# A two-layer graph network on one core: the hand-overs of the attention pass moved to later steps, relation products in bfloat16, window numbers loaded in pairs

### What is the reference?

```python
enh = x + 0.1 * query_emb
Q, K, V = (enh @ Wq + bq), (enh @ Wk + bk), (enh @ Wv + bv)     # N x 4 heads x 64
mod_k = K[src] + 0.2 * rel_w[edge_relations][:, None, :]
scores = einsum('ehd,ehd->eh', Q[dst], mod_k) / 8
ex = exp(scores - segment_max(scores, dst)[dst])
w = ex / segment_sum(ex, dst)[dst]
agg = segment_sum(w[:, :, None] * V[src], dst)
```

### What does the change do?

The pieces of the chain on TensorE each move one step later, and so do the turns of the one-hots; the sums move from 16 to 17 steps after the scores and the adds from 17 to 18. Within a TensorE step the order becomes relations, queries of the same group, turns of the group before, chain piece, sums. Two copies of the chain go from ScalarE to VectorE (the exponential stays with ScalarE). The number of the window comes from a table with two numbers packed in one integer, read every second step. The relation table is split in three bfloat16 parts whose sum is the float32 value, and each relation product is three bfloat16 matmuls in place of one in float32.

```diff
-WEIGH_LAG, SUM_LAG, ADD_LAG = BATCH + 5, BATCH + 6, BATCH + 7
+TURN_LAG, WEIGH_LAG, SUM_LAG, ADD_LAG = 1, BATCH + 5, BATCH + 7, BATCH + 8
...
-    CHAIN = 31
+    CHAIN = 33
...
-        rel_fifth = sb("rel_fifth", [RELS, HD], F32)
+        rel_rest = sb("rel_rest", [RELS, HD], F32)
+        rel3 = sb("rel3", [RELS, 3, HD], BF16)
...
-        hot_r = sb("hot_r", [RELS, SL, GE], F32)
+        hot_r = sb("hot_r", [RELS, SL, GE], BF16)
...
+                pair = []
 
                 def queries(r, b):
                     g, h = RING * r + b, b % SL
-                    win = pe.value_load(t.dst_win[0:1, bass.ds(g, 1)], min_val=0, max_val=NW - 1)
+                    if b % 2 == 0:
+                        pair[:] = [pe.value_load(t.dst_pair[0:1, bass.ds(RING // 2 * r + b // 2, 1)], min_val=0, max_val=NW * NW - 1)]
+                    win = pair[0] // NW if b % 2 == 0 else pair[0] % NW
                     query = t.table[:, bass.ds(win, 1), 0:D].rearrange("p a m -> p (a m)")
-                    pe.wait_ge(s.hots, g + 1)
                     wait_count(pe, s.multiplied, g - 1)
                     for q in range(TPG):
                         last = mm(ps_q[b % 2][:, q, :], hot_t[:, h, q * P:(q + 1) * P], query, start=True, stop=True)
@@ -1135,10 +1140,15 @@
 
                 def relations(r, b):
                     g, h = RING * r + b, b % SL
+                    pe.wait_ge(s.hots, g + 1)
                     wait_count(pe, s.with_rel, g - 1)
                     for q in range(TPG):
-                        last = mm(ps_r[b % 2][:, q, :], hot_r[:, h, q * P:(q + 1) * P], rel_fifth[:, :], start=True, stop=True)
+                        for part in range(3):
+                            last = mm(ps_r[b % 2][:, q, :], hot_r[:, h, q * P:(q + 1) * P], rel3[:, part, :], start=part == 0, stop=part == 2)
                     last.then_inc(s.rel_ready, 1)
+
+                def edges_by_node(r, b, lag):
+                    g, h = RING * r + b - lag, (b - lag) % SL
                     wait_count(pe, s.hot_kept, g)
                     for q in range(TPG):
                         last = turn(ps_h[:, q, :], hot_t[:, h, q * P:(q + 1) * P], t.ident[:, :])
@@ -1155,41 +1165,35 @@
                 def step(r, b):
                     if live(r, b, 0):
                         relations(r, b)
-                    if live(r, b, SUM_LAG):
-                        sums(r, b, SUM_LAG)
-                    if live(r, b, -1):
-                        queries(r if b < RING - 1 else r + 1, (b + 1) % RING)
-                    at0 = chain_of(r, b, 0)
-                    if at0:
-                        k = at0[0]
+                        queries(r, b)
+                    if live(r, b, TURN_LAG):
+                        edges_by_node(r, b, TURN_LAG)
+                    if chain_of(r, b, 1):
+                        k = chain_of(r, b, 1)[0]
                         pe.wait_ge(s.chain, CHAIN * k + 2)
-                        wait_count(pe, s.factored, k)
                         turn(ps_c[0:ROWS, 0:P], masked[:, :, :].rearrange("p h n -> p (h n)"), t.ident[:, :])
                         turn(ps_c[0:ROWS, P:2 * P], key4[:, :, :].rearrange("p h n -> p (h n)"), t.ident[:, :]).then_inc(s.rows_turned, 1)
-                    at1 = chain_of(r, b, 1)
-                    if at1:
-                        k = at1[0]
-                        pe.wait_ge(s.chain, CHAIN * k + 6)
-                        pe.wait_ge(s.keys_kept, k + 1)
+                    if chain_of(r, b, 2):
+                        k = chain_of(r, b, 2)[0]
+                        pe.wait_ge(s.chain, CHAIN * k + 7)
                         one = t.ident[0:ROWS, 0:ROWS]
                         mm(ps_c[0:1, 0:ROWS], top[:, 0:1], one, start=True, stop=True)
                         mm(ps_c[0:1, ROWS:2 * ROWS], top[:, P - 1:P], one, start=True, stop=True)
                         mm(ps_c[0:1, 2 * ROWS:3 * ROWS], key_row[:, 0:1], one, start=True, stop=True)
                         mm(ps_c[0:1, 3 * ROWS:4 * ROWS], key_row[:, P - 1:P], one, start=True, stop=True).then_inc(s.ends_out, 1)
-                    at2 = chain_of(r, b, 2)
-                    if at2:
-                        k = at2[0]
-                        pe.wait_ge(s.chain, CHAIN * k + 21)
+                    if chain_of(r, b, 3):
+                        k = chain_of(r, b, 3)[0]
+                        pe.wait_ge(s.chain, CHAIN * k + 22)
                         for side in range(2):
                             mm(ps_c[0:ROWS, 320 + side:321 + side], carry[:, side, :, :].rearrange("p h n -> p (h n)"), t.ones[0:1, 0:1],
                                start=True, stop=True)
                         mm(ps_c[:, 324:324 + HEADS], lane_row[:, :], down[:, :], start=True, stop=True).then_inc(s.carried, 1)
-                    at3 = chain_of(r, b, 3)
-                    if at3:
-                        k = at3[0]
-                        pe.wait_ge(s.chain, CHAIN * k + 28)
+                    if chain_of(r, b, 4):
+                        k = chain_of(r, b, 4)[0]
+                        pe.wait_ge(s.chain, CHAIN * k + 30)
                         turn(ps_c[:, 400:400 + ROWS], top[:, :], t.ident[0:ROWS, 0:ROWS]).then_inc(s.maxed, 1)
-                queries(0, 0)
+                    if live(r, b, SUM_LAG):
+                        sums(r, b, SUM_LAG)
                 pipeline(pe, step)
 
             @block.scalar
@@ -1204,28 +1208,19 @@
                     last.then_inc(s.scaled, 1)
 
                 def step(r, b):
-                    at1 = chain_of(r, b, 1)
-                    if at1:
-                        act.wait_ge(s.rows_turned, at1[0] + 1)
-                        nc.scalar.activation(key_row[:, :], ps_c[0:ROWS, P:2 * P], ACT.Copy).then_inc(s.keys_kept, 1)
-                    at3 = chain_of(r, b, 3)
-                    if at3:
-                        k = at3[0]
-                        act.wait_ge(s.carried, k + 1)
-                        wait_count(act, s.chain, CHAIN * k)
-                        nc.scalar.activation(factor[:, :], ps_c[:, 324:324 + HEADS], ACT.Exp, scale=float(HD) ** -0.5).then_inc(s.factored, 1)
+                    if chain_of(r, b, 5):
+                        k, _, slot = chain_of(r, b, 5)
+                        act.wait_ge(s.chain, CHAIN * k + 31)
+                        nc.scalar.activation(kv[:, slot:slot + BATCH, :, WT:SLOTW].rearrange("p g q h -> p (g q) h"),
+                                             shifted[:, :, :].rearrange("p h n -> p n h"), ACT.Exp, scale=float(HD) ** -0.5).then_inc(s.weighed, 1)
+                        nc.scalar.activation(factor[:, :], down_lane[:, :], ACT.Exp, scale=float(HD) ** -0.5).then_inc(s.factored, 1)
                     if live(r, b, WEIGH_LAG):
                         scale(r, b, WEIGH_LAG)
-                    if live(r, b, 0):
-                        act.wait_ge(s.turned, RING * r + b + 1)
-                        act.wait_ge(s.with_rel, RING * r + b + 1)
-                        nc.scalar.activation(kv[:, b, :, 0:P], ps_h[:, :, :], ACT.Copy).then_inc(s.hot_kept, 1)
-                    at4 = chain_of(r, b, 4)
-                    if at4:
-                        k, _, slot = at4
-                        act.wait_ge(s.chain, CHAIN * k + 29)
-                        nc.scalar.activation(kv[:, slot:slot + BATCH, :, WT:SLOTW].rearrange("p g q h -> p (g q) h"),
-                                             shifted[:, :, :].rearrange("p h n -> p n h"), ACT.Exp, scale=float(HD) ** -0.5).then_inc(s.weighed, 1)
+                    if live(r, b, TURN_LAG):
+                        g, slot = RING * r + b - TURN_LAG, (b - TURN_LAG) % RING
+                        act.wait_ge(s.turned, g + 1)
+                        act.wait_ge(s.with_rel, g + 1)
+                        nc.scalar.activation(kv[:, slot, :, 0:P], ps_h[:, :, :], ACT.Copy).then_inc(s.hot_kept, 1)
                 pipeline(act, step)
 
...
-                ts(rel_fifth[:, :], rel[:, :], 0.2, None, ALU.mult).then_inc(s.rel_made, 1)
+                ts(rel[:, :], rel[:, :], 0.2, None, ALU.mult).then_inc(s.rel_made, 1)
+                dve.wait_ge(s.rel_made, 1)
+                v.tensor_copy(rel3[:, 0, :], rel[:, :]).then_inc(s.rel_made, 1)
+                dve.wait_ge(s.rel_made, 2)
+                tt(rel_rest[:, :], rel[:, :], rel3[:, 0, :], ALU.subtract).then_inc(s.rel_made, 1)
+                dve.wait_ge(s.rel_made, 3)
+                v.tensor_copy(rel3[:, 1, :], rel_rest[:, :]).then_inc(s.rel_made, 1)
+                dve.wait_ge(s.rel_made, 4)
+                tt(rel3[:, 2, :], rel_rest[:, :], rel3[:, 1, :], ALU.subtract).then_inc(s.rel_made, 1)
...
+                pair = []
+
                 def add_group(r, b, lag):
                     g, slot = RING * r + b - lag, (b - lag) % RING
-                    win = dve.value_load(t.dst_win[0:1, bass.ds(g, 1)], min_val=0, max_val=NW - 1)
+                    if b % 2 == 0:
```

(45 more changed lines are left out.)

### What did one profiled run look like?

The page is one execution under the profiler, slowest core; times in us unless marked ns, Lnnn a source line. Parts: engine busy times, 40 slices in busy tenths (PEclk is TensorE's granted clock), DMA queues, the critical chain, the costliest instruction groups (busy, mean ns, idle before and its releaser), DMA issues. The chain is left out here.

```text
span 2306.5 us, 48115 instructions
## 1 busy us (share of the span) xinstructions
PE 1861.3 (81%) x7418; PEld 1315.1 (57%) x7419; DVE 1689.3 (73%) x4853; ACT 1231.4 (53%) x4740; POOL 1157.9 (50%) x1660
## 2 busy tenths in 40 slices
PE   7689887887888709997877888887888888888586
PEld 5467666665665507665435665665665666566343
DVE  1994477777776729999707787888888888888467
ACT  2123587666776709997220455554555555555610
POOL 1000377777777759997006244444444444444072
PEclk8768899888888959999995788888798888888855
DMA  3034366555555419996237355565565555658321
GB/s 99 6 108 154 86 171 166 154 155 153 146 150 147 122 54 269 269 270 186 68 103 215 98 161 143 142 159 144 135 162 143 148 153 143 157 154 128 82 74 44
DMA packets 331370, 324.21 MB, mean 141 GB/s; under 512 B 96936, under 2 KB 290342, under 8 KB 331134
## 3 DMA queue, kind: packets, MB, share of 16 engines
q1 hardware_dynamic: 274942, 154.06, 27.1%
q0 software_dynamic: 56320, 169.13, 24.5%
HBM read 241.72 MB, written 87.98 MB: 143 GB/s over the span
## 5 line engine op out<-in xcount | busy, mean ns | idle before, releaser
L1116 POOL DMA_INDIRECT layer_edges_kv<-keys_and_values,layer_edges_at x440 | 419.4, 953 | 620.0 <-PE layer_edges_ps_s L1152 405.9
L674 POOL DMA_INDIRECT rows_by_src<-layer_edges_row,layer_edges_at x440 | 435.3, 989 | 223.5 <-issue 219.2
L1203 ACT ACTIVATE layer_edges_kv<-layer_edges_kv 128x64 f32<-128x64 f32 x1760 | 440.7, 336 | 1.1
L632 PE MATMUL layer_edges_ps_f<-all_table,layer_edges_hot 128*128 x880 | 282.7, 449 | 49.2 <-ACT layer_edges_row L659 47.9
L1152 PE MATMUL layer_edges_ps_s<-layer_edges_kv 128*128 128x264 f32 x880 | 278.4, 445 | 40.4 <-DVE all_acc L1279 31.0
L1133 PE MATMUL layer_edges_ps_q<-all_table,layer_edges_hot_t 128*128 x880 | 289.0, 460 | 20.8 <-DVE layer_edges_hot_r L1255 20.5
L764 PE MATMUL layer_sum_ps<-layer_sum_rhs,layer_sum_hot 128*128 128x260 f32 x880 | 220.8, 409 | 57.7 <-POOL layer_sum_rhs L732 57.7
L1222 ACT ACTIVATE layer_edges_kv<-layer_edges_ps_h 128x256 f32<-128x256 f32 x220 | 84.1, 382 | 335.7 <-DVE layer_edges_prod L1260 335.2
L625 PE MATMUL layer_edges_ps_a<-all_table,layer_edges_hot 128*128 128x100 f32 x880 | 213.9, 379 | 51.0 <-DVE layer_edges_terms L562 39.6
L1133 PEld LDWEIGHTS layer_edges_ps_q<-all_table,layer_edges_hot_t 128*128 128x128 f32 x880 | 195.3, 232 | 85.3 <-issue 51.2
L632 PEld LDWEIGHTS layer_edges_ps_f<-all_table,layer_edges_hot 128*128 128x128 f32 x880 | 176.8, 219 | 107.6 <-issue 85.3
(11 more groups left out here) (275 smaller groups left out, 3110.0 us busy)
## 6 DMA issues: line engine op xcount, KB each, us to landing
layer_sum_rin<-rows_by_src SPq DMA_DIRECT2D x220, 264.0 KB, 3.2
layer_edges_wide<-edge_rows SPq DMA_DIRECT2D x220, 128.0 KB
layer_edges_wide<-edge_rows SPq DMA_DIRECT2D x220, 64.0 KB
rows_by_src<-prepare_neutral SPq DMA_DIRECT2D x50, 264.0 KB
rows_by_src<-layer_edges_row,layer_edges_at POOLq DMA_INDIRECT x440
layer_edges_kv<-keys_and_values,layer_edges_at POOLq DMA_INDIRECT x440, 3.6
layer_edges_wide<-edge_rows SPq DMA_DIRECT2D x220, 32.0 KB
layer_edges_edge<-edge_records SPq DMA_DIRECT2D x220, 8.0 KB
```

The lines of the kernel that those rows point to most:

```text
L632: last = nc.tensor.matmul(ps_f[b % 2][:, q, 0:HEADS * FH], hot[:, b, 1, q * P:(q + 1) * P], feats, start=True, stop=True)
L674: pool.indirect_dma_start(t.rows_dram, bass.IndirectOffsetOnAxis(ap=at[:, b, q:q + 1], axis=0), row[:, b, q, :], None, bounds_check=NROWS - 1,
L1116: pool.indirect_dma_start(kv[:, b, q, 0:KVROW], None, t.both_dram, bass.IndirectOffsetOnAxis(ap=at[:, b // BATCH, b % BATCH * TPG + q:b % ...
L1203: last = nc.scalar.activation(v, v, ACT.Copy, scale=kv[:, slot, q, WT + h:WT + h + 1])
```

### What were the times without the change?

| what | value |
|---|---|
| median time, three runs | 2311.01 us |
| time of the profiled execution | 2308.21 us |
| its span | 2306.5 us |
| PE busy | 1861.3 us (81%) |
| DVE busy | 1689.3 us (73%) |
| ACT busy | 1231.4 us (53%) |
| POOL busy | 1157.9 us (50%) |
| mean granted TensorE clock | 0.837 of full speed |

### Did it help?

Change in run time: -3.5%.

The kernel after took 2228.45 us (median of four runs, 2222.13 to 2230.36) against 2312.62 us before (four runs). The ratio is 0.9647, with a 95% interval of 0.9616 to 0.9678: 84 us less. The profiled execution took 2228.63 us, its span is 2226.8 us, and the mean granted clock is 0.851 (0.837 before).

What follows compares the result with a forecast made beforehand. VectorE was taken as nearest to the bound, left idle when TensorE is held or slowed. Half its idle time, 75 us, less 9 us of copies gives 66; with shorter slow steps 71 us, so 2240 us, range 2175 to 2298.

Steps and rivals of the forecast that it cites:

- VectorE's idle time as the reserve: In the pass, VectorE idles about 0.69 us a group; half of that, 0.34 us times 220 groups, 75 us, should go.
- 9 us of copies: On VectorE, two added copies a batch, about 0.4 us together, were to cost 9 us in 22 batches.
- the pairs: Ahead of VectorE's add, paired window numbers were to take up to half of 54.8 us of issue time, less unpacking.
- The change gives TensorE a step of lead over VectorE at every hand-over: At hand-overs in the pass, TensorE was to gain one step of lead, ending waits at the chain pieces.
- The wait ahead of the carries ... should go: On TensorE, the wait of 36.9 us in 600 us ahead of the carries was to go, with other pieces' waits.
- the bfloat16 products: On TensorE, relation products in bfloat16 were to shorten its step by 0.2 to 0.4 us, counting only where TensorE is last.
- The feared way round: TensorE, with less work, gets the low clock almost half the time; kernel near 2330 us. Slower by over 0.5%: chance 0.08.

### Why the time fell, and where the prediction was right and wrong

**The main cause.** Most of the 84 us came because VectorE's own step got shorter in two places: one register load of a window number in two steps where there was one in each, and a bfloat16 write of the relation's one-hot. With single loads put back on both engines the kernel took 2271.0 us against 2228.5 (43 us); with single loads on TensorE alone it took 2228.1 us, so the 43 us are VectorE's. With the relation products and their one-hot back in float32 it took 2274.7 us (46 us); with only the products in float32 and the cheap write kept, 2247.7 us, so 27 us go with VectorE's write and 19 us with TensorE's products (20 and 21 us from the first score to the last of the profiled executions). The hand-overs, moved alone, took 2307.3 us against 2310.1 before, a ratio of 0.9989 (0.9974 to 1.0003). The other two parts without the moved hand-overs took 2242.2 us, which is 68 of the 84 us.

**Right in kind, and not in size: VectorE's idle time as the reserve.** The prediction read VectorE as busy for 84% of the pass and 0.69 us of idle time a group, and expected about half of that back, 75 us; no row gave the half. The busy share did not show which engine was last: in 300 us of the pass TensorE's matmul side was busy for 253.8 us and VectorE for 251.1. The runs showed it: 110 loads more on TensorE cost nothing, on VectorE 43 us. TensorE still came last in places, as the 19 us of its shorter products show. In the stretch that holds the whole pass VectorE's idle time went from 185.6 to 127.4 us: 58 us, just under a third. By group there are 38 us less ahead of the add, 18 us less ahead of the first product and 10 us less ahead of the first one-hot. VectorE's busy time, which the prediction let grow by 9 us of copies, fell by 21 us (774.4 to 753.6), although the copies came: the cheaper one-hot gave 15 us, and the rest was not taken apart.

**Right in size: the pairs.** The prediction allowed the window numbers in pairs up to half of 54.8 us of issue time in 143 groups, which is 42 us in 220, less the unpacking. With the pairs undone the kernel lost 43 us. Of this, 35 us stand as issue time ahead of the add (77.6 before, 42.2 after). That 42 and 43 fit so closely is in part luck, since a load costs more than the idle time it shows: in the kernel after, two undisturbed adds stand 3.10 us apart with a load and 2.71 us without, 0.39 us, of which 0.31 us are idle time and the rest is that the add no longer begins before the product ahead of it ends. The view of the single instructions in VectorE's queue shows the load itself, kernel before and then after (count, nanoseconds least/median/most):

```profile
L1275 DVEq TENSOR_LOAD <-all_dst_win x220: 298/305/334, 1293.4 to 2175.5; - x110
```

```profile
L1282 DVEq TENSOR_LOAD <-all_dst_pair x110: 298/305/326, 1279.1 to 2094.7; - x110
```

305 ns a load, 220 of them before and 110 after. The two copies moved to VectorE were put at 9 us; they are busy for 6.2 and 3.3 us.

**Wrong: "The change gives TensorE a step of lead over VectorE at every hand-over. The wait ahead of the carries ... should go".** This step failed twice. The wait did not go: over the whole pass it is 44.1 us after and 55.8 before. And its length does not tell the time: with only the hand-overs moved it fell to 26.9 us and the time stayed; with the old hand-overs and the two other parts it was longest, 64.5 us, at 2242.2 us. The reading that fits is that TensorE waits there because it is ahead of VectorE, which is no loss while VectorE is the slower. Nor was a step of lead gained at every hand-over: the queries, made a step ahead before, are made in the same step now. With only the hand-overs moved, VectorE's 26.1 us of waiting for the relations fell to 1.6 us, and 17.1 us of waiting for the queries and 9 us of copies came in their place. On top of the other two parts the hand-overs are worth at most 14 us (2242.2 to 2228.5), of which an estimated 4 us are the 11 loads fewer on VectorE that come with them.

**Wrong in size: the bfloat16 products.** The prediction saw only TensorE's side, a step shorter by 0.2 to 0.4 us that counts only where TensorE is last, and left "a little" for it, 5 us. With the products and their one-hot in float32 again the kernel lost 46 us. Of these, 19 us came with TensorE's products, which got 0.31 us shorter at the high clock level and 0.61 us at the low one; VectorE's waits for queries and relations are 21 us with float32 products and the cheap write, and 0.9 us after. A part of the 19 us may be the clock, whose granted share in the pass is 0.85 in that kernel and 0.87 after. The other 27 us came with VectorE, whose write of the one-hot went from 359 to 290 ns when its output became bfloat16; the diff has this as a change of one type, and the prediction put it at nothing. The write itself accounts for 14 to 15 us, and some 6 us lie ahead of the pass, whose first score stood anywhere from 1226 to 1235 us in the eight profiled kernels; the last 6 or so stay open.

That the sum came out near, 71 us against 84, is in part luck: it expected 17 us too much of VectorE's idle time, and left out a fall of VectorE's busy time where it had 9 us of growth. What carried the gain was not the lead of TensorE that the prediction put first, but the loads and the write on VectorE.

**The feared way round did not come.** The prediction feared that TensorE, with less to do in a step, would get the low clock for longer and end the kernel near 2330 us. The granted clock over the whole pass is 0.87 after and 0.84 before, though TensorE's matmul side is busy for 712 us of it against 807. Undoing the bfloat16 part lowers it to 0.84 again (1215 to 2050 us), and moving the hand-overs alone gives 0.81 against 0.83 before.

The Trainium skill, "VectorE: DVE Perf Modes", section "What auto-detection actually checks", gives a one-source operation in SBUF its fastest mode only if every tensor is 16-bit. The int16 to bfloat16 one-hot meets that condition and the int16 to float32 one does not: 290 against 359 ns agrees in direction, and the size of the step between the modes is not tested by any run here. The Trainium skill, "TensorE: Matmul & The Clock Gate", section "Weight-path perf modes — Fast Weight Load (FWL) and DoubleRow", keeps the fast weight load for 128 columns of a type other than float32. The trace agrees in direction: the mean weight load of the relation products was 218 ns in float32 and is 99 ns in bfloat16.

### What carries over to other kernels?

A wait counts only on the engine that bounds the stretch: here TensorE waited for 27 us at the carries in a kernel of 2307 us and for 64.5 us in one of 2242, while 43 us sat in register loads that the groups of VectorE show only as issue time ahead of its add. When a producer's order is changed, look for the wait that takes the place of the one removed (relations for queries), and price every type in the diff on the engine that writes it, not only on the one that reads it. Taking each part out of the finished kernel, and not only adding it to the old one, is what separated three parts that had looked like one, and showed that they overlap: 43 and 46 us one at a time, 79 us together.

### What did the runs show of the hardware that was not expected?

- A register load from SBUF took 305 ns in VectorE's queue and cost about 0.4 us (43 us of the kernel's time for 110 loads; 89.7 us of issue time ahead of the add that uses it with 220 loads, 42.2 us with 110). The same load on TensorE, 302 ns in its queue, cost nothing that could be measured (2228.1 against 2228.5 us).
- Three bfloat16 matmuls a tile are shorter than one in float32 with 64 columns: 0.35 against 0.66 us for both tiles at the high level of the clock, 0.50 against 1.11 us at the low one.
- A 64x256 one-hot from int16 took 290 ns into bfloat16 and 359 ns into float32 on the mean. Keeping only the bfloat16 write, with the products in float32, was worth 27 us, 20 of them between the first score and the last.
